# Constants, low weight parts and residual rows made inside the fill and drain turns of two stages, and four products with the identity issued as transposes

### What is the reference?

```python
h = tokenizer(x)                    # depthwise 5-tap convolution, stride 2, norm over time, PReLU: (32, 188, 64)
h = h + alibi(layernorm(h))         # 8 heads of 32, ALiBi bias, causal softmax, output projection
h = h + experts(layernorm(h))       # 4 heads x 4 experts of 16, see below
h = h + taylor(layernorm(h))        # 8 heads of 8, second-order polynomial attention
h = h + mixture(layernorm(h))       # top-2 of 8 experts, 64 -> 128 -> 64, gelu

# of experts(x):
sx = jnp.einsum('bsh,ndh->bnsd', x, hl_w) + hl_b[None, :, None, :]
...                                 # causal attention of each expert, gate: mixed
resid = sx[jnp.arange(nh), jnp.arange(nh)]      # rows 0..3 of the batch, head n of row n
hn = layernorm(mixed + resid, ln_g, ln_b)
```

### What was edited?

The experts' and Taylor's constant tiles are allocated for the whole kernel and filled by GpSimd in earlier turns: the experts' in ALiBi's turns 3, 4, 5, B + 1 and B + 3, Taylor's in the experts' turns B + 3 to B + 5. The low weight parts are made in the experts' turns B + 1 and B + 2. The block `residual_rows` is gone; its work is done in ALiBi's turns B to B + 4, its normalisation by ScalarE. The waits on all constants ahead of the loops are gone. The four products with the identity become transposes.

```diff
@@ expert_attention
-    residual_rows(env, residual)
@@ tokenizer, GpSimd
             nc.gpsimd.tensor_copy(w_parts[:, 0], whole[:]).then_inc(parts_set, 1)
-            pool.wait_ge(parts_set, 2)
-            nc.gpsimd.tensor_tensor(rest[:], whole[:], w_parts[:, 0], ALU.subtract).then_inc(parts_set, 1)
-            pool.wait_ge(parts_set, 3)
-            nc.gpsimd.tensor_copy(w_parts[:, 1], rest[:]).then_inc(parts_set, 1)
-            nc.gpsimd.tensor_copy(w_parts[:, 2], w_parts[:, 0]).then_inc(parts_set, 1)
-            pool.wait_ge(parts_set, 5)
-            nc.gpsimd.tensor_tensor(w_parts[0:C, 2], rest[0:C], w_parts[0:C, 1], ALU.subtract).then_inc(parts_set, 1)
@@ alibi_attention, GpSimd's turn
+                if isinstance(t, int) and t == 3:
+                    expert_queries()
+                if isinstance(t, int) and t == 4:
+                    expert_keys()
+                if isinstance(t, int) and t == 5:
+                    expert_masks()
                 if valid(t - 1):
                     spread_keys(t - 1, odd)
                 if valid(t - 3):
                     causal(t - 3, 1)
+                if isinstance(t, int) and t == B:
+                    residual_rstds()
+                if isinstance(t, int) and t == B + 1:
+                    expert_values()
+                if isinstance(t, int) and t == B + 3:
+                    expert_zeros()
@@ alibi_attention, TensorE
                 need(pe, sem["q_used"], used(t - 1, "q"))
+                pe.sem_inc(sem["settled"], 1)
                 for h in range(HALVES):
-                    last = nc.tensor.matmul(X[:, 1, h * P:(h + 1) * P], xn[:, h].rearrange("p a c -> p (a c)"),
-                                            ident[0:P, 0:P], start=True, stop=True)
+                    last = nc.tensor.transpose(X[:, 1, h * P:(h + 1) * P], xn[:, h].rearrange("p a c -> p (a c)"),
+                                               ident[0:P, 0:P])
...
+                if isinstance(t, int) and t == B + 3:
+                    residual_transposed()
+                if isinstance(t, int) and t == B + 4:
+                    residual_projected()
...
+            def residual_projected():
+                pe.wait_ge(sem["xT_used"], B + 2)
+                pe.wait_ge(sem["t_used"], 2 * U * B)
+                for i in range(ROWS):
+                    last = nc.tensor.matmul(T[0:P, 1, i * D:(i + 1) * D], res_xT[:, i, :],
+                                            w("hl", C)[:, (i // HALVES) * D:(i // HALVES + 1) * D], start=True, stop=True)
+                last.then_inc(sem["r_full"], 1)
@@ alibi_attention, ScalarE's turn
+                if isinstance(t, int) and t == B + 2:
+                    act.wait_ge(sem["rstd_ready"], B + 1)
+                    for i in range(ROWS):
+                        last = nc.scalar.activation(res_xn[:, i, :], stream[:, i, :], ACT.Identity,
+                                                    bias=res_centre[:, i:i + 1], scale=res_rstd[:, i:i + 1])
+                    last.then_inc(sem["xn_ready"], 1)
...
@@ alibi_attention, VectorE's turn
+                if isinstance(t, int) and t == B:
+                    residual_statistics()
...
+                if isinstance(t, int) and t == B + 4:
+                    dve.wait_ge(sem["r_full"], 4 * B + 2)
+                    nc.vector.tensor_tensor(residual[:].rearrange("p h (n d) -> p n h d", n=NH),
...
@@ expert_attention, GpSimd's turn
+                if isinstance(t, int) and t == B + 1:
+                    weight_parts_low()
+                if isinstance(t, int) and t == B + 2:
+                    weight_parts_last()
+                if isinstance(t, int) and t == B + 3:
+                    taylor_masks()
+                if isinstance(t, int) and t == B + 4:
+                    taylor_temperatures()
+                if isinstance(t, int) and t == B + 5:
+                    taylor_fills()
@@ expert_attention, TensorE
+            def turn(t, name, rows, src):
+
+                before = use_before(t, name)
+                if before:
+                    pe.wait_ge(sem[before[0]], before[1])
+                pe.sem_inc(sem["settled"], 1)
+                for h in range(HALVES):
+                    last = nc.tensor.transpose(X[0:rows, h * P:(h + 1) * P], src(h), ident[0:P, 0:P])
                 last.then_inc(sem[name + "_full"], 1)
...
-                        fill(t, "znT", by_halves(128, P, lambda h: zn[odd][:, h].rearrange("p a c -> p (a c)"),
-                                                 lambda h: ident[0:P, 0:P]))
+                        turn(t, "znT", 128, lambda h: zn[odd][:, h].rearrange("p a c -> p (a c)"))
...
-                        fill(t, "xT", by_halves(C, P, lambda h: xn[:, h, :], lambda h: ident[0:P, 0:P]))
+                        turn(t, "xT", C, lambda h: xn[:, h, :])
...
-            pe.wait_ge(sem["consts"], CONSTS)
@@ taylor_attention, the engines ahead of their loops
-            pe.wait_ge(consts, CONSTS)
...
-            act.wait_ge(consts, CONSTS)
...
-            dve.wait_ge(consts, CONSTS)
@@ mixture, TensorE
                     need(pe, gateT_ready, r)
+                    pe.sem_inc(fence, 1)
                     for h in range(HALVES):
-                        last = nc.tensor.matmul(GT[0:E, h * P:(h + 1) * P], gate[p][:, h, :], ident[0:P, 0:P],
-                                                start=True, stop=True)
+                        last = nc.tensor.transpose(GT[0:E, h * P:(h + 1) * P], gate[p][:, h, :], ident[0:P, 0:P])
```

More of the change, by code:

```diff
@@ L45 @@
 TS = float(TD) ** 0.25
-TS2, TS4 = TS * TS, TS ** 4
+DIST = TD // 2 + 1
+F = DIST * TD
+HC = 128 // F
+CHUNKS = [(a, min(HC, TH - a)) for a in range(0, TH, HC)]
+V1 = TD + 1
 WEIGHTS = {}
@@ L87, in build @@
         w_parts = sb("w_parts", [128, 3, E * (HID + 1)], BF16)
+        whole = sb("whole", [128, E * (HID + 1)])
+        rest = sb("rest", [128, E * (HID + 1)])
         def w(name, rows=128):
@@ L93, in build @@
         env = dict(nc=nc, stream=stream, w=w, ident=ident, identb=identb, ones=ones,
-                   neg_half=neg_half, residual=residual, w_parts=w_parts)
+                   neg_half=neg_half, residual=residual, w_parts=w_parts, whole=whole, rest=rest,
+                   expert=expert_tiles(nc, ctx), taylor=taylor_tiles(nc, ctx))
         tokenizer(env, x_t, tok_w, weights, wsb)
@@ L99, in build, with expert_tiles, sb, two @@
         mixture(env, out)
+def expert_tiles(nc, ctx):
+    def sb(name, shape, dt=F32):
+        return ctx.enter_context(nc.sbuf_tensor("ex_" + name, shape, dt))
+    def two(name, shape, dt=F32):
+        return [sb(f"{name}{i}", shape, dt) for i in range(2)]
+    return dict(
+        one_row=sb("one_row", [128, 1]), eye=sb("eye", [128, 128], BF16), maskA=sb("maskA", [128, 128], BF16),
+        maskB=sb("maskB", [128, 64], BF16), ewkb=sb("ewkb", [128, NH, 128], BF16), ewqb=sb("ewqb", [128, NE * 128], BF16),
+        vals=two("vals", [128, 2, NH, 32]), negmaxA=two("negmaxA", [128, 128], BF16),
+        negmaxB=two("negmaxB", [128, 160], BF16), zn=two("zn", [P, HALVES, 2, C]), sxT=two("sxT", [128, 192]),
+        kT=two("kT", [128, 192]), qTb=two("qTb", [128, NE, 192], BF16), z=sb("z", [P, HALVES, 2, C]),
+        h1m=sb("h1m", [C + 1, N]), glog=sb("glog", [P, HALVES, NE + 1, NH, NE]))
+def taylor_tiles(nc, ctx):
+    def sb(name, shape, dt=F32):
+        return ctx.enter_context(nc.sbuf_tensor("ta_" + name, shape, dt))
+    def two(name, shape, dt=F32):
+        return [sb(f"{name}{i}", shape, dt) for i in range(2)]
+    return dict(
+        qkn=two("qkn", [P, HALVES, 2 * C + 1]), mask2=sb("mask2", [HC * F, HC, V1]), twice=sb("twice", [HC * F, HC, V1]),
+        mask1=sb("mask1", [C + 1, TH, V1]), mask_kv2=sb("mask_kv2", [HC * F, TH, V1]), temp2=sb("temp2", [HC * F, TH]),
+        v1=two("v1_", [P, HALVES, TH, V1]), least=sb("least", [P, HALVES, 16]),
+        kk=two("kk", [P, HALVES, len(CHUNKS) * HC, DIST, TD]), qT=two("qT", [C + 1, N]), xT=two("xT", [C + 1, N]),
+        yT=two("yT", [C + 1, N]))
 def clear_semaphores(nc, sems):
@@ L404, in alibi_attention @@
     nc, stream, w = env["nc"], env["stream"], env["w"]
-    ident, neg_half, w_parts = env["ident"], env["neg_half"], env["w_parts"]
+    ident, neg_half, w_parts, residual = env["ident"], env["neg_half"], env["w_parts"], env["residual"]
     U = HEADS // QUAD
@@ L455, in alibi_attention @@
         added = sb("added", [P, HALVES, C])
+        ROWS = NH * HALVES
+        res_stats = sb("res_stats", [P, ROWS, 6])
+        res_moments = sb("res_moments", [P, ROWS, 2])
+        res_var = sb("res_var", [P, ROWS])
+        res_rstd = sb("res_rstd", [P, ROWS])
+        res_centre = sb("res_centre", [P, ROWS])
+        res_xn = sb("res_xn", [P, ROWS, C])
+        res_xT = sb("res_xT", [C, ROWS, P])
         R = psum("R", [128, 512])
@@ L490, in _ @@
         def _(pool):
+            ex = env["expert"]
             count = [0]
@@ L527, in constants, with expert_queries @@
```

(210 more changed lines are left out.)

71 lines of the change are left out of this document (13 added, 58 removed).

### What did one profiled run look like?

How to read it: one execution, slowest core, us unless ns; L and a number is a source line. 1 busy time by engine, 2 the same in 40 slices (tenths; PEclk the granted TensorE clock), 3 DMA queues, 4 the chain that set the end, 5 groups by cost and what they waited for, 6 DMA issues and landing times. The chain is left out here.

```text
span 1539.9 us, 47398 instructions
## 1 busy us (share of the span) xinstructions
PE 1359.4 (88%) x16310; PEld 979.1 (64%) x16310; DVE 1048.6 (68%) x3423; ACT 804.5 (52%) x2165; POOL 732.7 (48%) x1499
## 2 busy tenths in 40 slices
PE   1299999999649999999999999983499999799997
PEld 1155555555426666666666666652389998699996
DVE  5346666666515778887887888775457777288886
ACT  2445555555216666666666666641335544466663
POOL 2545555555233545555555555543545554354540
PEclk9999999999769999999999999995589999699998
DMA  3000000000000000000000000000000000000000
GB/s 143 0 2 2 0 0 0 0 0 0 1 1 2 2 2 1 0 0 0 0 0 0 0 0 0 0 1 0 1 1 0 0 0 1 1 7 5 10 9 12
DMA packets 6981, 7.93 MB, mean 5 GB/s; under 512 B 6272, under 2 KB 6272, under 8 KB 6784
## 3 DMA queue, kind: packets, MB, share of 16 engines
q1 hardware_dynamic: 6912, 7.02, 1.4%
HBM read 5.48 MB, written 1.54 MB: 5 GB/s over the span
## 5 line engine op out<-in xcount | busy, mean ns | idle before, releaser
L1108 POOL TENSOR_SCALAR_AFFINE_SELECT ex_pT<-ex_pT 128x512 f32<-128x512 f32 (+1 forms) x256 | 127.1, 520 | 203.3 <-ACT ex_pT L1319 196.7
L1384 DVE TENSOR_REDUCE ex_negmaxA<-ex_R 128x4 bf16<-128x512 f32 x128 | 88.6, 692 | 48.1 <-PE ex_R L1158 47.0
L2189 ACT ACTIVATE mo_hT<-mo_H,mo_b 128x188 f32<-128x188 f32 x256 | 86.2, 418 | 57.6 <-PE mo_H L2115 57.5
L1299 ACT ACTIVATE ex_pT<-ex_T 128x496 f32<-128x496 f32 x128 | 74.8, 584 | 64.7 <-PE ex_T L1196 63.8
L1761 POOL TENSOR_TENSOR ta_kk<-ta_ext 94x320 f32<-94x320 f32 x64 | 60.5, 963 | 98.6 <-DVE ta_qkn L1959 98.6
L1098 POOL TENSOR_TENSOR ex_zrstd<-ex_zvar,neg_half 94x16 f32<-94x16 f32 x34 | 100.5, 2956 | 2.8
L736 ACT ACTIVATE al_pT<-al_T 128x496 f32<-128x496 f32 x128 | 75.1, 587 | 50.1 <-PE al_T L628 50.1
L2125 PE MATMUL mo_Y<-wsb,mo_hT 128*94 128x64 f32 x1024 | 96.0, 248 | 0.2 <-DVE mo_weighted L2253 0.2
L2125 PEld LDWEIGHTS mo_Y<-wsb,mo_hT 128*94 128x94 f32 x1024 | 91.0, 164 | 0.4 <-issue 0.3
L551 POOL TENSOR_SCALAR_AFFINE_SELECT al_pT<-al_pT 128x512 f32<-128x512 f32 (+1 forms) x128 | 63.5, 519 | 54.4 <-ACT al_pT L736 32.8
L840 DVE RECIPROCAL al_rec<-al_O 128x188 f32<-128x188 f32 x64 | 84.7, 1323 | 4.3 <-PE al_O L645 4.3
(11 more groups left out here) (363 smaller groups left out, 4055.4 us busy)
## 6 DMA issues: line engine op xcount, KB each, us to landing
tok_xin<-x_t SPq DMA_DIRECT2D x4, 760.0 KB, 7.8
wsb<-weights SPq DMA_DIRECT2D x1, 2308.0 KB, 13.9
out<-stream SPq DMA_DIRECT2D x16, 94.0 KB
tok_par<-tok_w SPq DMA_DIRECT2D x1, 4.5 KB, 1.6
```

The costliest lines, as they stand in the source:

```text
L1108: nc.gpsimd.affine_select(out=view, in_=view, compare_op=ALU.is_ge, fill=0.0, base=shift, pattern=[[0, NH], [1, cols]], channel_multiplier ...
L1299: nc.scalar.activation(pT[e % 2][:, 2:4, :], T[:, 2:4, 0:PAIR], ACT.Exp).then_inc(sem["tB_used"], 1)
L1384: red(negmaxA[e % 2][:, D::32], R[:, 0, :].rearrange("p (n s) -> p n s", n=NH), AX.X, ALU.max, negate=True)\
L2189: nc.scalar.activation(hT[p][:, e, :], HB[e // 2 % 2][:, (e % 2) * N:(e % 2 + 1) * N], ACT.Gelu, bias=b1[:, e:e + 1]).then_inc(h_ready, 1)
```

### How fast was the old version?

| | |
|---|---|
| time, median of 3 | 1546.78 us (1541.25 to 1547.04) |
| profiled execution, time / span | 1542.01 us / 1539.9 us |
| busy: PE, DVE, ACT, POOL | 1359.4, 1048.6, 804.5, 732.7 us |
| mean granted clock of TensorE | 0.944 |
| last tokenizer store (ACT) ends, first ALiBi instruction | 56.3 us, 64.1 us |
| block `residual_rows` | 414.0 to 424.9 us |
| experts' constants (GpSimd) | 425.9 to 439.2 us |
| Taylor's constants (GpSimd) | 1084.3 to 1093.0 us |
| granted clock, 100 to 380 us and 500 to 1000 us | 1.00 |
| granted clock, 420 to 440 us and 1040 to 1110 us | 0.50 |
| PE busy, 500 to 1000 us | 493.6 us (DVE 398.9, ACT 310.6, POOL 268.4) |
| start to start of the four `ident` products: ALiBi xT, mixture gate | 0.51 us, 0.43 us |

### Faster or slower?

New time over old: 0.9603, so faster.

The kernel after the change takes 1484.17 us (median; 1483.84 to 1485.42), before it 1546.91 us (1541.25 to 1548.23). The ratio is 0.9603 with an interval of 0.9578 to 0.9627: 4% faster, and 62.7 us less.

The account below looks back on a forecast made before the run. TensorE, back to back at clock 1.00, was taken to bound steady turns, a serial chain the time between stages. 1546.8 - 33 (boundaries) - 28 (transposes) = 1486 us; predicted 1487, range 1468 to 1512 us.

Parts of the forecast that it names:

- The pauses: Between stages: removing waits and boundary work takes off 21 us before the experts, 8.5 before Taylor, 5.5 at the tokenizer's end.
- the start of a block: Between ALiBi and the experts: only a block start of about 2 us is left behind the change.
- The added residual work: Last ALiBi turn: it gets eight projections and one sum, about 2.5 us at the low clock.
- The cost of the moved work: ALiBi's turns 3 to 5: the constants, 5 us in all, may hold up the fill; 2 us charged.
- 7 us before each power: Expert drain: GpSimd is mostly idle in the turns that get moved work, 7 us before each power.
- The transposes: ALiBi, experts, mixture: transposes replacing identity products save 37 us over 32 rows, counted as 28 us.
- three quarters: Transpose sites: other engines are 70 to 80% busy and part turns into waits, so 28 of 37 us count.
- The two waits added to TensorE's turns: Each turn: they eat the transposes' gain; with moved work holding up drains, about 1555 us; slower 0.02.

### Why was the prediction right?

Predicted were 1487 us (its terms add up to 1486); 1484.17 us were measured. The main cause is twofold, and both parts have been measured alone: on the kernel before, the four transposes alone gave 24 us (1522.27 against 1546.22), and the moved work alone 31 us (1514.91). Both mechanisms were those of the prediction. That the sum came within 3 us is in part luck, as errors in its terms went both ways.

- **The pauses were serial, and are gone.** The prediction took 35 us of them, by rows in which VectorE waits for GpSimd's constants: 21 between ALiBi and the experts, 8.5 ahead of Taylor, 5.5 at the tokenizer's end. They gave 23.1, 8.8 and 6.4 us, 38.3 in all. Of the missing 3 us, 1.7 are the start of a block, which was taken as 2 us and costs VectorE 0.3 us; 0.9 are the tokenizer's end. With Taylor's constants put back at the head of their stage the kernel took 1492.92 us, 8.8 more, the whole pause.
- **The added residual work was sized well:** eight projections and one sum were put at 2.5 us at the low clock, and 2.3 us lie between ALiBi's last store and the end of the sum.
- **The cost of the moved work was put in the wrong place.** The prediction charged 2 us for constants in ALiBi's first turns, and nothing for the experts' drain, because GpSimd idles there. ALiBi's first turns took 47.5 us after the change and 47.4 before it, in executions in which a matmul that takes 0.63 us at the low clock was first seen shorter at the same point, 23.6 us into the stage. The idle time that was read as 7 us before each power holds for the last two powers only (7.0 us); ahead of the two before them it is 5.6 and 4.1 us. And an idle engine was not free to use: the experts' drain lost 4.2 us in two turns (14.6 and 14.2 us against 12.4 and 12.2), since VectorE's instructions with two SBUF inputs were held up while GpSimd made the weight parts (3.30 us instead of 0.77). With the parts back in the tokenizer the turns were 12.3 and 12.2 us. The kernel as a whole then took 1484.91 us: making the parts there costs about as much as it saves in the drain.
- **The transposes were near in sum and wrong by stage.** The prediction took the start-to-start time of Taylor's transpose, 0.16 us, for all four sites, which gave 37 us, and then counted three quarters of it, because it read the other engines as 70 to 80% busy: 7 in ALiBi, 14 in the experts, 6 in the mixture. That is 28 us, and the transposes alone gave 24. Both factors were off. The sites went from 0.51 to 0.31 or 0.40 us (ALiBi, mean 0.36), from 0.50 to 0.19 and from 0.47 to 0.26 (experts), from 0.42 to 0.25 (mixture); over 32 rows that is 27 us and not 37. And in the experts' turns, where VectorE is 80%, ScalarE 62% and GpSimd 54% busy, nothing had to be taken off. ALiBi's loop got 3.9 us shorter. The experts' turns went from 18.1 to 17.4 us on average, 0.65 us each and more than the 0.52 us of the two slots; the stage gave 21.5 us with the transposes alone, and 18.3 in the kernel after, where the weight parts take 4.2 back. The mixture's steady turns stayed at 5.8 and 6.2 to 6.3 us: there VectorE is busy for 128.9 of 150 us, and TensorE, freed earlier, waited for it. Only its last four full turns are shorter, by 1.8 us in all (5.0, 5.7, 5.8, 5.6 against 6.0, 6.0, 6.0, 5.9). The two waits added to TensorE's turns did not eat the gain.

ALiBi's product before the change and what follows it:

```profile
202.21 0.58 PE L666 MATMUL al_X<-ident,al_xn 94*128 94x94 f32 x4
202.72 0.77 PE L645 MATMUL al_O<-al_pT,al_v 128*32 128x188 f32 x16
```

and its transpose after it:

```profile
204.30 0.33 PE L768 MATMUL al_X<-ident,al_xn 94*128 94x94 f32 x2
204.70 0.77 PE L746 MATMUL al_O<-al_pT,al_v 128*32 128x188 f32 x16
```

Why the next matmul starts 0.31 or 0.40 us behind this transpose and 0.19 us behind the experts' has not been shown.

The wait in the mixture is to be seen in TensorE's timeline after the change; the last row carries the wait:

```profile
1382.44 0.33 PE L2178 MATMUL mo_GT<-ident,mo_gate 94*8 94x94 f32 x2
1382.69 0.54 PE L2185 MATMUL mo_B<-wsb,mo_gateT 8*94 8x64 f32 x4
1383.17 0.34 PE L2194 MATMUL mo_XT<-identb,mo_xs 94*128 94x94 bf16 x4
1383.81 1.54 PE L2163 MATMUL mo_Y<-wsb,mo_hT 128*94 128x64 f32 x16 [0.30 <-DVE mo_weighted L2291]
```

With the gate as a product the next matmul came 0.42 us after it and not 0.25, and `mo_Y` followed 0.17 us behind `mo_XT` without a wait.

- **The profiles differ by 57.9 us and the medians by 62.7.** In the profiled execution of the kernel before TensorE's clock held until shortly before the end of Taylor's drain, in that of the kernel after it did not (226.3 and 231.7 us for the stage). A second profile of the unchanged kernel before had 231.8 us as well.
- **The two parts alone add up to 55 us, not 63.** In the profiled executions they give 17.3 and 26.4 us, 43.7 together against 57.9. The missing 14.2 us lie where the clock rises and falls: ALiBi's first turns took 5.7 us longer with the transposes alone and 3.3 us longer with the moves alone, and the early fall in Taylor's drain, 5 us, is in both and so counted twice. That the 7 us missing in the medians have the same cause is not shown: only one execution of each kernel was profiled in most cases. Eight executions of the kernel after lay within 2.1 us, seven of the kernel before as far apart as 11 us.

### What carries over to other kernels?

Between pipelined stages, a row in which every engine waits for constants is a serial cost of its whole length, and moving them into the drain of the stage before paid the pause back in full where, as with Taylor's constants, the moved work held up nothing there. Short instructions and pure fills cost nothing measurable in the drain here; GpSimd instructions of 1 to 2 us that read SBUF held up VectorE's instructions with two SBUF inputs, and belong where none of those is on the chain. A saving on TensorE's slots is to be counted stage by stage: where another engine is busy for 86% of the turn, as in this mixture, the steady turns gave nothing; where TensorE sets the turn they gave about the slots (0.15 us in ALiBi's turns for slots of 0.15, 0.65 us in the experts' for 0.52). And the new length of a slot is read at its own site: a transpose at another place of the kernel had less than half the start-to-start time of ALiBi's.

### What did the hardware show?

- A float32 transpose of two halves took, from its start to the start of the next matmul at a granted clock of 1.00, 0.16 us in Taylor (94 x 64), 0.19 and 0.26 us in the experts (94 x 128 and 94 x 64), 0.25 us in the mixture (94 x 8) and 0.31 or 0.40 us in ALiBi (94 x 128); the plain product with the identity took 0.42 to 0.51 us. The product has two records to a half, the transpose one.
- One kernel's clock falls and rises at different points in different executions. Taylor's last turns were 5.6, 2.8, 2.2 us in two of eight profiles and about 9.8, 4.5, 2.2 in the six others (stages of 226.2 and 226.3 us against 231.2 to 231.8), and the kernel before is in both groups. In ALiBi's first turns the records show a granted clock of 1.00 from the start, but the durations do not agree with it. In the kernel before one matmul of 512 columns took 0.63 us up to 83 us, 0.41 us at 87.75 and 0.38 us from 92 us on; with the transposes alone, where the stage starts at the same time, it still took 0.63 us at 94 us, and that stretch was 5.7 us longer. Each of these was seen in one profile; two profiles of the kernel before differ by 1.1 us there. The timeline of the kernel before:

```profile
87.75 0.41 PE L592 MATMUL al_R<-al_biasA,al_eye 128*128 128x512 bf16 x1
```

and of the run with the transposes alone:

```profile
87.33 0.63 PE L592 MATMUL al_R<-al_biasA,al_eye 128*128 128x512 bf16 x1
94.03 0.63 PE L592 MATMUL al_R<-al_biasA,al_eye 128*128 128x512 bf16 x1
...
105.11 0.38 PE L592 MATMUL al_R<-al_biasA,al_eye 128*128 128x512 bf16 x1
```

- More transposes and fewer products in the steady turns left the granted clock at 1.00 (460 to 950 us, and 1285 to 1450 us, after the change).
